# Graph attention and expert layer on one core: the routing of the first eight node tiles is interleaved with the last tile's output projection, and the gating is moved up to match

## The chip, the core and the metric

One NeuronCore of a Trainium2 chip runs the whole program. It has a matrix engine (TensorE, "PE" in the profile, whose weight loads stand in a row of their own, "PEld"), a vector engine (VectorE, "DVE"), a scalar engine (ScalarE, "ACT"), GpSimd ("POOL") and a queue engine (SyncE, "SP") that here only issues DMAs. The engines run their own instruction streams in order and wait for one another through semaphores. The metric is the device time of one launch in microseconds (us); less is better. Before the change the median of three runs is 1488.53 us (1487.29 to 1488.84).

## The reference, cut to what matters

The program takes 1250 nodes of 768 features and 20000 edges. A graph attention block comes first, an expert layer after it:

```python
x = x + gnn(layernorm(x))      # 3 attention layers of 4 heads; their outputs side by side: 1250 x 2304
                               # gnn ends with relu(node_emb @ W_out + b_out)
x = x + ffn(layernorm(x))

def ffn(xf):                                     # 8 experts, top 2, capacity int(1.2 * 1250 / 8) = 187
    logits = xf @ Wg
    scores, idx = top_k(logits, 2)
    weights = softmax(scores)
    for k in range(2):
        onehot = idx[:, k, None] == arange(8)
        pos = cumsum(onehot, axis=0) - 1         # place of each node in its expert's queue
        keep = pos_of_chosen < capacity
        ...                                      # gather rows, two matmuls with silu, scatter back
```

The place of a node in its expert's queue depends on every node ahead of it, so the routing needs the gates of all earlier nodes.

## The kernel before, in words

The nodes are cut into 10 tiles of 125 (`NT`, `T`). The part that the change touches begins when the attention heads are done, and is the output projection with the gating and routing that follow it.

The projection of one tile multiplies 18 chunks of 128 features (`k`) by `W_out`. Three chunks at a time make a "pair" (six pairs a tile; `n = 6 t + pair` counts them from 0 to 59). Each chunk is split in a high and a low part, so that a pair is 3 x 3 x 2 = 18 matmuls of 384 columns (L731). The supply of a pair runs over four engines with a ring of three buffers:

- SP loads the embedding chunk from memory (`EBs<-emb_t`, L406), once VectorE is done with the pair three before it.
- ScalarE makes the high part (`EBh`, L939), once the load is there and TensorE is done with the pair three before.
- VectorE makes the low part (`EBl`, L1322).
- TensorE multiplies; the last pair's matmuls signal that the tile's product is complete (`s_pj`).

Into this loop other work is woven, always at a fixed pair of a tile:

- VectorE, pair 2 of tile t: `rows_out(t - 1)` (L1299 to L1310) adds the residual to the product of tile t - 1, normalises the rows, and writes `y`. SP then stores `y` (L434), ahead of the first loads of the next tile in SP's order; the residual rows of a tile (`xr`, or `hsbuf`, L431) are loaded between pair 0's and pair 1's embedding chunks.
- TensorE, after pair 4 of tile t: six transposes of `y` of tile t - 1 (`gate_transposes`, L682).
- ScalarE: `y_store(t)` (L961) copies these transposes to `yT`. It stands in ScalarE's order behind `EBh` of pair 1 of the tile two later, `if n % PAIRS == 1 and n > 2 * PAIRS: y_store(n // PAIRS - 2)`. ScalarE runs ahead of TensorE, so this happens while TensorE is in pair 5 of the tile before. The last two stand behind the loop.
- TensorE, after pair 5 of tile t: `gate_logits(t - 1)` (L692), six products of `yT` with the gate weights, 8 columns wide, which wait for `y_store`.
- VectorE, pair 4 of tile t: `gate(t - 2)` (L1275 to L1284) takes the two best experts of each node and makes one-hot rows.
- TensorE, after pair 3 of tile 9: `expert_counts(0, 8)` (L702, L707), 36 small matmuls that count the queue places of the first eight tiles. `ROUTED` is 8.

Behind the loop VectorE runs `route(0, 8)` (L1336 to L1358): twelve small linked operations, then 16 pairs of one-hot rows (`ohs`, `oht`). Then come `rows_out(9)`, `gate(8)`, `gate(9)`, `route(8, 10)`, and the list of tokens (`tokI`, L1366), which GpSimd waits for to gather the experts' rows. On TensorE the loop is followed by `token_table(0, 8)` (L715), further counts, the transposes and logits of tile 9, and the rest of the counts and of the table.

The order on each engine is the order of the code; no scheduler moves anything.

Of the kernel before, what the change touches and what calls it, by code (L numbers as in the profile page):

```python
# [23 lines left out]
F32 = mybir.dt.float32  # L24
# [6 lines left out]
ALU = mybir.AluOpType  # L31
# [6 lines left out]
NT = N // T  # L38
# [8 lines left out]
PAIRS = HEADS_ALL // 2  # L47
# [16 lines left out]
TOPK = 2  # L64
# [7 lines left out]
def gnn_moe(nc, x, src, dst, W_ah, b_ah, Wl, a_src, a_dst, bl, W_out, b_out, Wg, W1, W2, out):  # L72
# [7 lines left out]
    with ExitStack() as ctx:  # L80
# [221 lines left out]
        ROUTED = NT - 2  # L302
# [206 lines left out]
        def _(pe):  # L509
# [176 lines left out]
            def gate_logits(t):  # L686
                pe.wait_ge(s_misc, 32)
                pe.wait_ge(s_yte, 2 * t + 2)
                if t >= 2:
                    pe.wait_ge(s_oh2, t - 1)  # L690
                for k in range(KT):
                    mm = pe.matmul(PS[0:T, 6 + t % 2, 0:EXPERTS], yT[t % 2][:, k, :], WgS[:, k, :],  # L692
                                   start=(k == 0), stop=(k == KT - 1))
                mm.then_inc(s_lg, 1)
# [23 lines left out]
            for n in range(NT * PAIRS):  # L718
                t, pair = divmod(n, PAIRS)
                if pair == 0 and t >= 2:  # L720
                    pe.wait_ge(s_pje, 2 * (t - 1))
                pe.wait_ge(s_ebl, n + 1)
                for q in range(3):
                    k = 3 * pair + q
                    if t == 0:
                        pe.wait_ge(s_wol, k + 1)
                    h, l = EBh[:, n % 3, q, :], EBl[:, n % 3, q, :]
                    for stationary, moving in ((h, Woh[k]), (h, Wol[:, k, :]), (l, Woh[k])):
                        for c in range(2):
                            last = k == LAYERS * KT - 1 and stationary is l  # L730
                            mm = pe.matmul(PS[0:T, 2 * (t % 2) + c, 0:HALF], stationary, moving[:, c * HALF:(c + 1) * HALF],  # L731
                                           start=(k == 0 and moving is Woh[k] and stationary is h), stop=last)
                            if last:
                                mm.then_inc(s_pj, 1)
                if k < LAYERS * KT - 1:
                    mm.then_inc(s_ec, 1)
                if pair == 3 and t == NT - 1:
                    pe.wait_ge(s_pje, 2 * (NT - 1))
                    expert_counts(0, ROUTED, 0, ROUTED)
                if pair == 4 and t >= 1:  # L740
                    gate_transposes(t - 1)
                if pair == 5 and t >= 1:
                    gate_logits(t - 1)
            token_table(0, ROUTED)
            expert_counts(ROUTED, NT, 0, ROUTED)
            gate_transposes(NT - 1)
# [278 lines left out]
        def _(v):  # L1025
# [246 lines left out]
            def gate(t):  # L1272

                v.wait_ge(s_lg, t + 1)
                link(v.tensor_copy(lg[:, t, :], PS[0:T, 6 + t % 2, 0:EXPERTS]))  # L1275
                link(v.max(top[:, t, :], lg[:, t, :]))
                link(v.max_index(tidx[:, t, :], top[:, t, :], lg[:, t, :]))
                link(v.tensor_copy(idxF[:, t, :], tidx[:, t, 0:TOPK]))
                for k in range(TOPK):

                    ins = v.tensor_scalar(ohp[:, t, k * EXPERTS:(k + 1) * EXPERTS], iota1[0:T, 0:EXPERTS], 1.0,
                                          idxF[:, t, k:k + 1], ALU.subtract, ALU.is_equal)
                link(ins)
                v.tensor_copy(oh2[:, t, :], ohp[:, t, :]).then_inc(s_oh2, 1)  # L1284
# [7 lines left out]
            def rows_out(t):  # L1292

                v.wait_ge(s_misc, 32)
                v.wait_ge(s_xr[t % 2], 16 * (t // 2 + 1))
                for c in range(2):
                    f = slice(c * HALF, (c + 1) * HALF)
                    v.wait_ge(s_pj, 2 * t + c + 1)
                    link(v.tensor_tensor(rr[c], PS[0:T, 2 * (t % 2) + c, 0:HALF], boB[0:T, f], ALU.add))  # L1299
                    v.scalar_tensor_tensor(out=x2[:, t, f], in0=rr[c], scalar=0.0, in1=xr[t % 2][:, f],  # L1300
                                           op0=ALU.max, op1=ALU.add).then_inc(s_pje, 1)
                    v.wait_ge(s_pje, 2 * t + c + 1)
                    link(v.bn_stats(st2[:, 6 * c:6 * c + 6], x2[:, t, f]))
                link(v.bn_aggr(mv2[:, 0:2], st2[:, :]))
                v.tensor_scalar(mv2[:, 2:3], mv2[:, 1:2], LN_EPS, None, ALU.add).then_inc(s_v2, 1)
                v.wait_ge(s_r2, t + 1)
                if t >= 2:
                    v.wait_ge(s_yd[t % 2], 16 * (t // 2))
                    v.wait_ge(s_yt, 2 * (t - 1))
                v.tensor_scalar(y[t % 2][:, :], x2[:, t, :], mv2[:, 0:1], rstd2[:, t:t + 1], ALU.subtract,  # L1310
                                ALU.mult).then_inc(s_y, 1)
                v.wait_ge(s_y, t + 1)

            def wout_low(k):
                v.wait_ge(s_woh, k + 1)
                v.tensor_tensor(Wol[:, k, :], Wo[:, k, :], Woh[k].bitcast(F32), ALU.subtract).then_inc(s_wol, 1)
            for n in range(NT * PAIRS):
                t = n // PAIRS
                if n == 0:
                    wout_low(0)  # L1320
                v.wait_ge(s_ebh, n + 1)
                v.tensor_tensor(EBl[:, n % 3, :, :], EBs[:, n % 3, :, :], EBh[:, n % 3, :, :].bitcast(F32),  # L1322
                                ALU.subtract).then_inc(s_ebl, 1)
                if n < PAIRS:
                    for k in range(max(1, 3 * n), 3 * n + 3):
                        wout_low(k)
                if n % PAIRS == 2 and t >= 1:
                    rows_out(t - 1)
                if n % PAIRS == 4 and t >= 2:
                    gate(t - 2)  # L1330

            def route(t0, t1):

                v.wait_ge(s_cum, 1 if t0 == 0 else 2)
                r = slice(t0, t1)
                link(v.tensor_tensor(ohp[:, r, :], ohp[:, r, :],  # L1336
                                     PS[0:T, 0, 16 * t0:16 * t1].rearrange("p (t e) -> p t e", e=16), ALU.mult))
                link(v.tensor_reduce(posk[:, r, :], ohp[:, r, :].rearrange("p t (k e) -> p t k e", k=TOPK), AX.X, ALU.add))
                v.tensor_scalar(keep[:, r, :], posk[:, r, :], float(CAP), None, ALU.is_lt)

                v.tensor_copy(rk[:, r, 0], posk[:, r, 0])
                link(v.tensor_scalar(rk[:, r, 1], posk[:, r, 1], float(CAP), None, ALU.add))

                v.tensor_scalar(tmpk[:, r, :], keep[:, r, :], -1000.0, 1001.0, ALU.mult, ALU.add)
                link(v.tensor_scalar(rsub[:, r, :], rk[:, r, :], float(T), None, ALU.is_ge))
                link(v.scalar_tensor_tensor(out=rsub[:, r, :], in0=rk[:, r, :], scalar=float(2 * T), in1=rsub[:, r, :],
                                            op0=ALU.is_ge, op1=ALU.add))
                link(v.scalar_tensor_tensor(out=rslot[:, r, :], in0=rsub[:, r, :], scalar=-float(T), in1=rk[:, r, :],
                                            op0=ALU.mult, op1=ALU.add))
                v.tensor_tensor(rslot[:, r, :], rslot[:, r, :], tmpk[:, r, :], ALU.add)  # L1350
                link(v.scalar_tensor_tensor(out=rtile[:, r, :], in0=idxF[:, r, :], scalar=float(RT), in1=rsub[:, r, :],
                                            op0=ALU.mult, op1=ALU.add))
                link(v.tensor_scalar(rtile[:, r, :], rtile[:, r, :], 1.0, None, ALU.add))

                for u in range(TOPK * t0, TOPK * t1):
                    t, k = divmod(u, TOPK)
                    v.tensor_scalar(ohs[:, u, :], iota1[0:T, 0:T], rslot[:, t, k:k + 1], None, ALU.is_equal)
                    v.tensor_scalar(oht[:, u, :], iota1[0:T, 0:EXPERTS * RT], rtile[:, t, k:k + 1], tokv[:, t:t + 1],  # L1358
                                    ALU.is_equal, ALU.mult).then_inc(s_tk, 1)
            route(0, ROUTED)  # L1360
            rows_out(NT - 1)
            gate(NT - 2)
            gate(NT - 1)
            route(ROUTED, NT)
            v.wait_ge(s_tku, 2)
            v.tensor_scalar(tokI[:, :], PS[0:T, 1, 0:EXPERTS * RT], float(N), None, ALU.add).then_inc(s_tok, 1)  # L1366

# [77 lines left out]
```

## Time and profile before

| what | value |
|---|---|
| time, median of three runs | 1488.53 us (1487.29 to 1488.84) |
| profiled execution, first to last instruction | 1489.8 us |
| TensorE busy | 1307.8 us (88%) |
| VectorE busy | 1098.4 us (74%) |
| ScalarE busy | 506.9 us (34%) |
| mean granted TensorE clock | 0.960 of full |
| output projection in the trace | from 996.1 to 1208.2 us |
| from its last matmul to the token list | 1208.2 to 1225.2 us |

The profile is of one execution; its span is the only time that it gives for itself. Rows are read as "start, duration, engine, line, operation, output<-inputs, count", and what stands in square brackets is the idle time of the engine before that row and what ended it. Durations of matmuls overlap, so that the distance from one start to the next is the cost.

### The profile page before, as it was taken

To read this page: it belongs to the slowest core of one execution; us is meant where nothing else is said; L and a number is where in the kernel's file an instruction comes from. 1 tells how busy PE (TensorE), PEld (TensorE's weight loads), DVE (VectorE), ACT (ScalarE), POOL (GpSimd) and SP (SyncE) were. 2 spreads that over 40 slices of the span, in tenths; PEclk is the share of its full clock that TensorE was granted. 3 is DMA by queue.
4 is the path that set the end of the run, shared out by engine and by line. 5 is a ranking of instruction groups with operands and counts; after the bars stand their busy time and mean duration, and the time that the engine had idled before them with its cause. 6 is when DMAs were issued, how large, how long until landed. Compare 5 with 4: busy or idle time off the path is not lost.

```text
span 1489.8 us, 20048 instructions
## 1 busy us (share of the span) xinstructions
PE 1307.8 (88%) x7017; PEld 1097.1 (74%) x7017; DVE 1098.4 (74%) x2456; ACT 506.9 (34%) x799; POOL 82.7 (6%) x90
## 2 busy tenths in 40 slices
PE   2799999999899979999999999999999967999900
PEld 1455666666455549999988999989999967999900
DVE  5699899999689799999998889865344464544323
ACT  6200233333111115454545554562111114554400
POOL 2300000000000000000000000000000002111041
PEclk9999999999999999999999999999999978999955
DMA  5300004021032431223231824124333327666255
GB/s 149 108 1 0 16 22 170 26 78 49 13 109 88 147 97 42 65 76 121 74 122 42 306 70 141 67 85 113 94 94 86 91 87 200 223 201 208 78 160 181
DMA packets 100008, 152.77 MB, mean 103 GB/s; under 512 B 36804, under 2 KB 66836, under 8 KB 99920
## 3 DMA queue, kind: packets, MB, share of 16 engines
q1 hardware_dynamic: 71548, 113.75, 24.8%
q10 hardware_dynamic: 18420, 20.74, 4.4%
q0 software_dynamic: 9952, 17.11, 4.1%
q8 instruction: 55, 0.90, 0.3%
q14 instruction: 33, 0.27, 0.1%
HBM read 111.35 MB, written 40.18 MB: 102 GB/s over the span
## 4 chain that ended last, share of the span: by engine, by line
PE 45%; DVE 19%; DMA 4%; issue 4%; POOL 2%; ACT 1%; POOLq 0%; DVEq 0%; ACTq 0%
PE PS L656 16%; PE PS L731 13%; DVE junk L1189 9%; DVE pr L1232 4%; PE PS L765 3%; PE PS L767 3%; PE PS L766 3%; DVE tt L1224 3%; POOL gg L503 2%; DMA gg<-expert_rows,rowI 1%; DMA asB<-logit_rows 1%; PE PS L759 1%; PE PS L642 1%; DMA expert_rows<-ye 1%; PE PS L603 1%
## 5 line engine op out<-in xcount | busy, mean ns | idle before, releaser
L656 PE MATMUL PS<-hs,pr 125*125 125x193 f32 x2400 | 406.6, 330 | 21.4 <-DVE pr L1232 15.3
L656 PEld LDWEIGHTS PS<-hs,pr 125*125 125x125 f32 x2400 | 394.2, 189 | 31.1 <-issue 16.1
L563 PE MATMUL PS<-W,x1T 128*125 128x384 f32 x720 | 257.1, 485 | 1.1 <-ACT hsbuf L843 0.6
L886 ACT ACTIVATE ex<-tt,as 125x1250 f32<-125x1250 f32 x120 | 158.0, 1344 | 117.7 <-DVE tt L1224 117.7
L1232 DVE SCALAR_TENSOR_TENSOR pr<-ex,CT 125x1250 f32<-125x1250 f32 x120 | 174.4, 1454 | 15.7 <-ACT ex L886 11.9
L1224 DVE SCALAR_TENSOR_TENSOR tt<-uB,as,vB 125x1250 f32<-125x1250 f32 x120 | 181.3, 1512 | 0.0
L563 PEld LDWEIGHTS PS<-W,x1T 128*125 128x125 f32 x720 | 133.2, 187 | 64.2 <-ACT hsbuf L843 1.2
L1189 DVE CUSTOM_DVE_ANT_0 junk<-asB,NEG 125x1250 bf16<-125x1250 f32 x120 | 168.3, 1453 | 12.6 <-DMA asB<-logit_rows 12.4
L580 PE MATMUL PS<-oh_dst,oh_src 128*125 128x417 f16 x600 | 131.9, 341 | 13.2 <-DVE oh_dst L1138 13.2
L580 PEld LDWEIGHTS PS<-oh_dst,oh_src 128*125 128x125 f16 x600 | 80.8, 136 | 77.5 <-issue 25.1
L539 PE MATMUL PS<-xnT,W 128*128 128x417 f32 (+1 forms) x216 | 95.9, 532 | 15.1 <-DMA W<-in_L_gnn_W_ah_dram 15.1
L1138 DVE TENSOR_SCALAR oh_dst<-iota,sorted 128x1251 f16<-128x1251 f16 x200 | 108.4, 542 | 0.0
L1322 DVE TENSOR_TENSOR EBl<-EBs,EBh 128x375 fp32r<-128x375 f32 x60 | 32.9, 550 | 99.9 <-ACT EBh L939 99.6
L854 ACT ACTIVATE cnt<-PS 125x1251 int16<-125x1251 f32 x50 | 60.8, 1216 | 116.0 <-PE PS L580 116.0
L731 PE MATMUL PS<-Wol,EBh 128*125 128x384 f32 x360 | 93.0, 340 | 0.0
L939 ACT ACTIVATE EBh<-EBs 128x375 fp32r<-128x375 f32 x60 | 31.2, 521 | 152.5 <-PE PS L731 96.7
L843 ACT ACTIVATE hsbuf<-PS 125x384 f32<-125x384 f32 x60 | 29.5, 491 | 146.3 <-PE PS L563 145.9
L765 PE MATMUL PS<-XgTh,W1h 128*128 128x376 f32 x192 | 64.9, 338 | 1.2 <-DVE XgTl L1388 1.2
L731 PEld LDWEIGHTS PS<-Wol,EBh 128*125 128x125 f32 x360 | 65.6, 187 | 0.0
L767 PE MATMUL PS<-XgTh,W1l 128*128 128x376 f32 x192 | 64.6, 337 | 0.0
L766 PE MATMUL PS<-XgTl,W1h 128*128 128x376 f32 x192 | 64.4, 335 | 0.0
L551 PEld LDWEIGHTS PS<-put,pick 125*128 125x128 f16 x320 | 28.0, 97 | 44.6 <-issue 27.3
(196 smaller groups left out, 1761.3 us busy)
## 6 DMA issues: line engine op xcount, KB each, us to landing
W1s<-in_L_ffn_W_dram SPq DMA_DIRECT2D x8, 1536.0 KB, 8.5
h_rows<-hsbuf ACTq DMA_DIRECT2D x60, 187.5 KB
hs<-h_rows SPq DMA_DIRECT2D x12, 937.5 KB
emb_t<-embT SPq DMA_DIRECT2D x6, 1875.0 KB, 13.4
EBs<-emb_t SPq DMA_DIRECT2D x60, 187.5 KB, 3.9
expert_rows<-ye ACTq DMA_DIRECT2D x24, 375.0 KB
asB<-logit_rows SPq DMA_DIRECT2D x12, 625.0 KB, 5.1
uB<-uv_rows SPq DMA_DIRECT2D x12, 625.0 KB
```

What stands on the lines that cost most here:

```text
L563: mm = pe.matmul(PS[0:T, 6 + i % 2, 0:HALF], x1T[:, k, t * T:(t + 1) * T], W[b][:, k, c * HALF:(c + 1) * HALF], start=(k == 0), stop=(k == ...
L580: mm = pe.matmul(PS[0:T, 3 * (g % 2) + c, 0:CHUNK], oh_src[b][:, :], oh_dst[b][:, c * CHUNK:(c + 1) * CHUNK], start=(q == 0), stop=(q == G ...
L656: mm = pe.matmul(PS[0:T, b, r * 256:r * 256 + CP], pr[u % DEPTH][:, dt * T:(dt + 1) * T], hs[head % 2][:, st, :], start=(st == 0 and r == ...
L731: mm = pe.matmul(PS[0:T, 2 * (t % 2) + c, 0:HALF], stationary, moving[:, c * HALF:(c + 1) * HALF], start=(k == 0 and moving is Woh[k] and ...
L765: pe.matmul(out_, wh, xh, start=first, stop=False)
L766: pe.matmul(out_, wh, xl, start=False, stop=False)
L767: return pe.matmul(out_, wl, xh, start=False, stop=last)
L886: act.activation(ex[u % DEPTH][:, :], tt[u % DEPTH][:, :], ACT.Exp, bias=as2[:, u:u + 1]).then_inc(s_ex, 1)
L1138: v.tensor_scalar(oh_dst[b][:, :], iota1[:, :], sorted_[:, ds(col + ST, 1)], None, ALU.is_equal).then_inc(s_oh, 1)
L1189: v.tensor_tensor_reduce(junk[n % 2][:, :], asB[j % 2][0:T, :], NEG[:, dt, :], 1.0, -3.0e38, ALU.add, ALU.max, mx_all[:, dt, j:j + 1]).the ...
L1224: v.scalar_tensor_tensor(out=tt[u % DEPTH][:, :], in0=uB[head % 2][0:T, :], scalar=as8[:, u:u + 1], in1=vB[head % 2][0:T, :], op0=ALU.add, ...
L1232: v.scalar_tensor_tensor(out=pr[u % DEPTH][:, :], in0=ex[u % DEPTH][:, :], scalar=3.0e38, in1=CTf[:, st * CW:st * CW + N], op0=ALU.min, op ...
```

## The change

Five places are edited. On TensorE, `gate_logits(t - 1)` no longer follows the last matmul of pair 5, but the twelfth of its eighteen, and `expert_counts(0, 8)` follows pair 2 of tile 9 and not pair 3. On VectorE, `gate(t - 2)` stands at pair 1 of tile t and not at pair 4; `route(0, 8)` is cut in two, its linked operations standing at pair 3 of tile 9, its one-hot rows half at pair 4 and half at pair 5; and `gate(8)` stands ahead of `rows_out(9)`. The order on ScalarE and SP is as before, and so is what is computed.

```diff
@@ TensorE
                             if last:
                                 mm.then_inc(s_pj, 1)
+                    if pair == 5 and t >= 1 and q == 1:
+                        gate_logits(t - 1)
                 if k < LAYERS * KT - 1:
                     mm.then_inc(s_ec, 1)
-                if pair == 3 and t == NT - 1:
+                if pair == 2 and t == NT - 1:
                     pe.wait_ge(s_pje, 2 * (NT - 1))
                     expert_counts(0, ROUTED, 0, ROUTED)
                 if pair == 4 and t >= 1:
                     gate_transposes(t - 1)
-                if pair == 5 and t >= 1:
-                    gate_logits(t - 1)
@@ VectorE
+            def route(t0, t1):
...
+            def route_onehots(u0, u1):
...
                 if n % PAIRS == 2 and t >= 1:
                     rows_out(t - 1)
-                if n % PAIRS == 4 and t >= 2:
+                if n % PAIRS == 1 and t >= 2:
                     gate(t - 2)
...
-            route(0, ROUTED)
+                if t == NT - 1 and n % PAIRS == 3:
+                    route(0, ROUTED)
+                if t == NT - 1 and n % PAIRS >= 4:
+                    u0 = (n % PAIRS - 4) * TOPK * ROUTED // 2
+                    route_onehots(u0, u0 + TOPK * ROUTED // 2)
+
+            gate(NT - 2)
             rows_out(NT - 1)
-            gate(NT - 2)
             gate(NT - 1)
             route(ROUTED, NT)
+            route_onehots(TOPK * ROUTED, TOPK * NT)
```

On TensorE, at the end of each of the tiles 1 to 8 (L731 are matmuls of the projection, `WgS,yT` the gate logits; `x2` and `x6` count matmuls):

```order
 L731 MATMUL PS<-Wol,EBh 125x384 x2
 L731 MATMUL PS<-Woh_c,EBl 125x384 x2
-L731 MATMUL PS<-Woh_c,EBh 125x384 x2
-L731 MATMUL PS<-Wol,EBh 125x384 x2
-L731 MATMUL PS<-Woh_c,EBl 125x384 x2
 L692 MATMUL PS<-WgS,yT 125x8 x6
+L731 MATMUL PS<-Woh_c,EBh 125x384 x2
+L731 MATMUL PS<-Wol,EBh 125x384 x2
+L731 MATMUL PS<-Woh_c,EBl 125x384 x2
```

The six logit products, and the wait of the first of them, now stand ahead of six projection matmuls of their tile, the last of which signal the tile's product.

On VectorE, from `y` of tile 7 to `rows_out(8)`, before (`lg` to `oh` is one gate):

```order
L1310 TENSOR_SCALAR y<-x,mv,rstd 125x768
L1322 TENSOR_TENSOR EBl<-EBs,EBh 128x375 x2
L1275 COPY lg<-PS 125x8
L1276 MAX top<-lg 125x8
L1277 MAX_INDEX tidx<-top,lg 125x8
L1278 CAST idxF<-tidx 125x2
L1281 TENSOR_SCALAR ohp<-iota,idxF 125x8 x2
L1284 CAST oh<-ohp 125x16
L1322 TENSOR_TENSOR EBl<-EBs,EBh 128x375 x4
L1299 TENSOR_TENSOR hsbuf<-PS,boB 125x384
```

The same place after the change (L1351 is now the line of `EBl`):

```order
L1310 TENSOR_SCALAR y<-x,mv,rstd 125x768
L1351 TENSOR_TENSOR EBl<-EBs,EBh 128x375 x5
L1275 COPY lg<-PS 125x8
L1276 MAX top<-lg 125x8
L1277 MAX_INDEX tidx<-top,lg 125x8
L1278 CAST idxF<-tidx 125x2
L1281 TENSOR_SCALAR ohp<-iota,idxF 125x8 x2
L1284 CAST oh<-ohp 125x16
L1351 TENSOR_TENSOR EBl<-EBs,EBh 128x375
L1299 TENSOR_TENSOR hsbuf<-PS,boB 125x384
```

The gate has moved three low parts later in the list, and is now of the tile one later: it stands right ahead of the low part of pair 2.

On VectorE at the end of the loop, before, the end of the one-hot rows and what follows:

```order
L1357 TENSOR_SCALAR ohs<-iota,rslot 125x125
L1358 TENSOR_SCALAR oht<-iota,rtile,tokv 125x24
L1299 TENSOR_TENSOR hsbuf<-PS,boB 125x384
L1300 SCALAR_TENSOR_TENSOR x<-hsbuf 125x384
L1303 BN_STATS st<-x 125x6
```

And after:

```order
L1343 TENSOR_SCALAR ohs<-iota,rslot 125x125
L1344 TENSOR_SCALAR oht<-iota,rtile,tokv 125x24
L1275 COPY lg<-PS 125x8
L1276 MAX top<-lg 125x8
L1277 MAX_INDEX tidx<-top,lg 125x8
L1278 CAST idxF<-tidx 125x2
L1281 TENSOR_SCALAR ohp<-iota,idxF 125x8 x2
L1284 CAST oh<-ohp 125x16
L1299 TENSOR_TENSOR hsbuf<-PS,boB 125x384
```

One gate, that of tile 8, has come between the one-hot rows and `rows_out(9)`.

## Rows read from the trace of the kernel before

**Rows 1.** One tile's stretch: busy PE, PEld, DVE, ACT, POOL; clock; DMA share; GB/s
```profile
1143.00:1164.00 21.00, 21.00 (x128) 20.97 (x127) 8.80 (x23) 3.85 (x8) 0.55 (x1) 1.00 0.36 93
```

**Rows 2.** Chain that ended last, tile 7: start, us, what
```profile
1161.06 3.16 PE PS L731 x18
1164.22 1.21 PE PS L692 x12
```

**Rows 3.** Timeline of TensorE's weight loads, tile 8's last pair
```profile
1183.73 0.36 PEld L731 LDWEIGHTS PS<-Woh_c,EBh 128*125 128x125 f32 x2
...
1184.79 1.45 PEld L692 LDWEIGHTS PS<-WgS,yT 128*125 128x125 f32 x12
```

**Rows 4.** Timeline of ScalarE, tiles 7 and 8
```profile
1164.32 0.52 ACT L939 ACTIVATE EBh<-EBs 128x375 fp32r<-128x375 f32 x1 [1.73 <-PE PS L731]
...
1182.21 0.52 ACT L939 ACTIVATE EBh<-EBs 128x375 fp32r<-128x375 f32 x1 [3.40 <-DMA EBs<-emb_t]
1182.63 0.84 ACT L961 ACTIVATE yT<-PS 128x375 f32<-128x375 f32 x2
```

**Rows 5.** Timeline of SP's queue, tiles 7 and 8
```profile
1170.66 0.27 SPq L434 DMA_DIRECT2D y_rows<-y  x1
...
1173.11 13.60 SPq L406 DMA_DIRECT2D EBs<-emb_t  x5
```

**Rows 6.** Stretches of one us: DMA share and GB/s in the last two columns
```profile
1170.00:1171.00 1.00, 1.00 (x8) 1.00 (x7) 0.96 (x2) 0.00 (x0) 0.00 (x0) 1.00 0.00 0
...
1183.00:1184.00 1.00, 1.00 (x8) 1.00 (x7) 0.31 (x1) 0.47 (x2) 0.00 (x0) 1.00 0.00 0
```

**Rows 7.** Timelines of weight loads and ScalarE, tile 1
```profile
1037.39 0.36 PEld L731 LDWEIGHTS PS<-Woh_c,EBh 128*125 128x125 f32 x2
...
1038.56 1.38 PEld L692 LDWEIGHTS PS<-WgS,yT 128*125 128x125 f32 x12
...
1019.28 0.52 ACT L939 ACTIVATE EBh<-EBs 128x375 fp32r<-128x375 f32 x1 [2.52 <-PE PS L731]
...
1037.60 0.84 ACT L961 ACTIVATE yT<-PS 128x375 f32<-128x375 f32 x2
```

**Rows 8.** Timeline of tile 9: counts, and VectorE's first one-hot row
```profile
1196.57 0.55 DVE L1322 TENSOR_TENSOR EBl<-EBs,EBh 128x375 fp32r<-128x375 f32 x1 [1.26 <-ACT EBh L939]
...
1198.73 0.13 PEld L707 LDWEIGHTS PS<-oh,tri 125*125 125x125 f16 x1
...
1200.94 0.30 PEld L731 LDWEIGHTS PS<-Woh_c,EBh 128*125 128x125 f32 x2
...
1203.36 0.26 DVE L1357 TENSOR_SCALAR ohs<-iota,rslot 125x125 f16<-125x125 f16 x1
```

**Rows 9.** Timeline of the end of the loop and behind it
```profile
1206.79 0.36 PEld L731 LDWEIGHTS PS<-Woh_c,EBh 128*125 128x125 f32 x2
...
1208.02 1.37 PE L692 MATMUL PS<-WgS,yT 128*125 128x8 f32 x12
...
1208.21 0.40 SPq L420 DMA_DIRECT2D W1s<-in_L_ffn_W_dram  x1
...
1209.12 0.55 DVE L1299 TENSOR_TENSOR hsbuf<-PS,boB 125x384 f32<-125x384 f32 x1
...
1219.29 0.17 DVE L1275 COPY lg<-PS 125x8 f32<-125x8 f32 x1 [3.39 <-PE PS L692]
...
1220.57 0.17 DVE L1284 CAST oh<-ohp 125x16 f16<-125x16 f32 x1
```

**Rows 10.** Stretches around pauses of TensorE; granted clock is the third column from the end
```profile
1012.30:1014.20 1.90, 0.00 (x0) 0.00 (x0) 1.62 (x3) 1.90 (x4) 0.00 (x0) 1.00 0.34 128
1014.40:1017.70 3.30, 3.30 (x11) 3.30 (x11) 2.44 (x4) 1.10 (x3) 0.00 (x0) 0.50 0.38 94
995.00:996.00 1.00, 0.00 (x0) 0.00 (x0) 0.53 (x2) 1.00 (x4) 0.00 (x0) 1.00 0.08 16
```

**Rows 11.** Chain that ended last, tile 0 behind the first of these pauses
```profile
1014.24 20.74 PE PS L731 x108
```

More of the change, by code:

```diff
@@ L1316, in wout_low @@
                 v.tensor_tensor(Wol[:, k, :], Wo[:, k, :], Woh[k].bitcast(F32), ALU.subtract).then_inc(s_wol, 1)
[L1317 to L1328, printed above, removed]
-                if n % PAIRS == 4 and t >= 2:
-                    gate(t - 2)
             def route(t0, t1):
@@ L1353, in route @@
                 link(v.tensor_scalar(rtile[:, r, :], rtile[:, r, :], 1.0, None, ALU.add))
-                for u in range(TOPK * t0, TOPK * t1):
+            def route_onehots(u0, u1):
+                for u in range(u0, u1):
                     t, k = divmod(u, TOPK)
@@ L1359, in route @@
                                     ALU.is_equal, ALU.mult).then_inc(s_tk, 1)
-            route(0, ROUTED)
+            for n in range(NT * PAIRS):
+                t = n // PAIRS
+                if n == 0:
+                    wout_low(0)
+                v.wait_ge(s_ebh, n + 1)
+                v.tensor_tensor(EBl[:, n % 3, :, :], EBs[:, n % 3, :, :], EBh[:, n % 3, :, :].bitcast(F32),
+                                ALU.subtract).then_inc(s_ebl, 1)
+                if n < PAIRS:
+                    for k in range(max(1, 3 * n), 3 * n + 3):
+                        wout_low(k)
+                if n % PAIRS == 2 and t >= 1:
+                    rows_out(t - 1)
+                if n % PAIRS == 1 and t >= 2:
+                    gate(t - 2)
+                if t == NT - 1 and n % PAIRS == 3:
[4 more added lines that the diff above has]
+            gate(NT - 2)
             rows_out(NT - 1)
-            gate(NT - 2)
             gate(NT - 1)
             route(ROUTED, NT)
+            route_onehots(TOPK * ROUTED, TOPK * NT)
             v.wait_ge(s_tku, 2)
```

## The prediction

> **What bounds the kernel now.** I read the stretches first: in one tile of the projection TensorE is busy 21.00 of 21.00 us at full clock, VectorE 8.80 and ScalarE 3.85 [rows 1]. In this loop only what TensorE does, or waits for, costs time, and each microsecond that it waits is paid in full. Then the chain that ended last: it stays on TensorE through the tiles, 3.16 us for a pair of 18 matmuls and 1.21 us for the gate logits of one tile [rows 2]. The chain names no other engine there, so moving VectorE's routing inside the loop can gain nothing by itself. Then I looked at how close the loop's other engines run, by their timelines [rows 3 to 5]. The logits need `yT`, which ScalarE writes behind the high part of pair 1 of the tile two later. That high part waited 3.40 us for its load and began at 1182.21; the two copies to `yT` began at 1182.63 and took 0.84, to 1183.47 [rows 4]. The logits' first weight load came at 1184.79 [rows 3]. So there were about 1.2 us to spare, and no wait shows.
>
> Why is that load late? SP issued it at 1173.11 and it landed at about 1182.15, 9 us later; ahead of it in the same queue stand the store of `y`, issued at 1170.66 once `rows_out` was through, a load of pair 0 and the residual rows [rows 5]. Before that store DMA is idle, and behind the landing it is idle again [rows 6]. So this is one burst, which begins with the store of `y`, and the store hangs on `rows_out`, which hangs on the end of the tile's product: the high part of pair 2 began at 1164.32, once the product was complete [rows 4], the store 6.34 us later, the copies to `yT` ended 19.15 us later.
>
> **The change part by part.** Name E the start of the high part of pair 2 (1164.32 for tile 7), which follows the tile's last matmul.
>
> *The logits' new place.* They are due six matmuls earlier, when the second chunk of pair 5 is done: the next weight load behind it started at 1183.73 for tile 8 [rows 3]. `yT` is ready for it at E + 19.27: the 19.15 above, and 0.12 for the signal, taken from tile 1, where the copies ended at 1037.60 + 0.84 = 1038.44 and the logits' weights began to load at 1038.56, at the latest they could [rows 7]. The same sum in tile 1 is 1038.56 - 1019.28 = 19.28 from its E [rows 7], so the distance holds at both ends of the loop.
>
> When will TensorE be there? Before, E + 19.41 for tile 8 (1183.73 - 1164.32), and in that stretch stand the 1.21 us of the previous tile's logits. Now those logits come ahead of the end of the product, and so ahead of E. What is left between E and the new place is 19.41 - 1.21 = 18.20 us. TensorE will be there at E + 18.20 and wait until E + 19.27: 1.07 us. Put otherwise, the logits now delay the product, the product delays `rows_out`, that delays the burst, and the copies come later by the same 1.21 us, while the place where they are needed has moved 1.06 us forward. The 1.2 us to spare do not cover both.
>
> The wait comes in each of tiles 1 to 8. In tile 1 nothing ahead has moved: `yT` is there at 1038.56 and the place at 1037.39 [rows 7], 1.17 us. Tiles 2 to 8 pay 1.07 each, 7.49. Tile 9's copies stand behind ScalarE's loop and wait for no load, so it pays nothing. The sum is 8.66 us, and since the load hangs on E and not on the clock, each tile's wait pushes the next tile's load along and the waits add up. Behind the waiting logits TensorE holds six matmuls of the same tile, and with them the product. Bounds: nothing (except tile 1's 1.17), if the load were not pushed; 1.17 in every tile, 9.4, if the distance were that of tile 1 throughout. I take the middle path's 8.66, since the tile rows give it.
>
> The Trainium skill, page "DMA: Bandwidth & Descriptors", section "Anatomy of one DMA — SWDGE (gpsimd) path", puts a DMA at a fixed 2.0 us plus its bytes at 436 GB/s, an estimate of 2.4 us for this load of 187.5 KB. By that it would land well ahead of its use and the change would cost only what the end of the loop does, 1489.2 us in all. The trace shows 9 us for the same load, on SP's queue and with others ahead of it, and the measurement decides.
>
> *The gate at pair 1.* It waits for the logits of the tile just before and stands ahead of the low part of pair 2. It needs some 1.45 us (1219.29 to the end of its last row at 1220.74) [rows 9], and the logits are through 1.05 us of matmuls ahead of the end of the product; `EBl` of pair 2 needs first the end of the product and a high part of 0.52 [rows 4]. So the gate is done as that becomes due: nothing, or up to 0.4 us on `rows_out` a tile, which would lengthen the wait above by as much. I take nothing.
>
> *Counts and routing in tile 9.* VectorE now waits in `route` for the counts with the low part of pair 4 behind it, which TensorE needs. From the counts' first weight load to the first one-hot row are 1203.36 - 1198.73 = 4.63 us [rows 8]; there the low part follows, 0.55 [rows 8], so it is ready 5.2 after that load. TensorE is busy with the counts for 2.21 (1200.94 - 1198.73) [rows 8] and with pair 3 for 3.16 [rows 2], 5.4 in all. It just fits. I take nothing; the bound is 0.55, a low part that comes a whole row late. The one-hot rows lie beside pairs 4 and 5.
>
> *The end of the loop.* Before, `rows_out(9)` began at 1209.12, held by the one-hot rows, though the product was complete at 1208.21, when SP's load that waits for it went out [rows 9]. That delay of 0.9 us goes. But the logits of tile 8 now run from 1206.79, take 0.17 for weights and the 1.37 of their row [rows 9], and end at 1208.33; `gate(8)` ahead of `rows_out` takes 1.45 more, to 1209.8. The product itself is complete at 1208.2 + 1.2 = 1209.4, so the gate is late next: + 0.68 us. Moving `gate(8)` here saves nothing later, because VectorE idled 3.39 us for tile 9's logits [rows 9] and the gate had its place in that idle time. Bounds: - 0.9 to + 1.2.
>
> The sum is 8.66 + 0.68 = 9.3 us. The profiled execution spans 1489.8 us and gives no other time for itself; the median of the runs, 1488.53, is 1.3 below it. The changed kernel should profile at 1499.1 and run at 1497.9.
>
> **The rivals.**
>
> *The clock falls.* TensorE stood still from 1012.30 to 1014.20, and from 1014.40 to 1017.70 the granted clock was 0.50, the lower level of 1.2 GHz; the pause of 995.00 to 996.00 left it at 1.00 [rows 10]. A wait of 1.07 alone is like the latter. But twelve matmuls of 8 columns stand right behind it, and no row shows such a pair. One fall costs 20.74 - 6 x 3.16 = 1.8 us [rows 2, 11]. If every second tile fell, 7.1 us more; a late TensorE waits less in the tile that follows, up to 1.07, so that four falls cost 2.8 net. Times 1500.7 to 1505.0.
>
> *The load is not pushed.* If the burst has slack that the queue order hides, the load of pair 1 lands by its issue, which stays where it is, and `yT` is ready at 1183.59, ahead of 1183.73 [rows 3, 4]. Then only tile 1 waits: 1.17 + 0.68, 1490.4. For it: SP issued it 2.45 us behind the store, not straight behind [rows 5]. Against it: the landing 9 us after the issue, and the same 19.28 us in tile 1, whose loop had no logits ahead of it. The page's figure above would speak for it. A half push, some 0.5 us a tile, gives 1494.
>
> *The other side: the delay behind the loop decides.* If `yT` were early enough everywhere, with tile 1's load as well, and the gate of tile 8 fitted under the last six matmuls, 1.05 us, then `rows_out(9)` would begin with its product and the 0.9 us would be gained: 1487.6. This decides once the logits of tile 8 and their gate end before the product does. Against it stand all of [rows 7] and the 1.45 of the gate.
>
> **How the numbers follow.** 0.68 for the forecast, 0.17 for the falling clock, 0.11 for the load that is not or half pushed, 0.04 for the other side. What a measurement here can tell from no change is about 0.2%, 3.0 us, so slower means above 1491.5. The forecast and the clock lie above, and so does half of the third case; 0.05 of the third and 0.03 of the last fall within; 0.01 is left for faster. I widen that to 0.88, 0.10 and 0.02. The range runs from 1494.0, the half push, to 1502.5, past four net falls; outside lie the not pushed load, the other side, and the worst of the clock.
>
> **What would show it.** In the changed profile: waits of TensorE for ScalarE's `yT`, eight of them and about 1.1 us each, where there were none; the tile period, E to E, at 22.0 us and not 20.9; the high part of pair 1 still waiting for its load, landing 17.9 us behind E; `rows_out(9)` straight behind `gate(8)`, about 0.4 us after its product; VectorE's idle time ahead of `gate(9)` longer by the gate's length. Right by luck it would be if the waits are absent and the time comes from a clock of 0.5 in the loop. Wrong it would be if the period stays at 20.9, which says that the load is not tied to the product.

## The result, and the profile after

The changed kernel takes 1497.63 us, the median of six runs (1494.97 to 1501.71), beside 1488.68 us for the kernel before (1484.77 to 1492.02, six runs). The ratio is 1.0066, with a 95% interval of 1.0046 to 1.0086: slower by 9.8 us (6.8 to 12.8); the two medians differ by 8.95. The forecast was slower by 9.4. The profiled execution of the changed kernel spans 1496.9 us, that of before 1489.8.

First the waits of the changed kernel in tiles 1 to 8, from 1018 to 1195 us, those of TensorE's weight loads: who waited for what, us in total, times, longest.

```profile
PEld PS L692 <- issue: 6.7, 7, 1.2
```

It is the only row of this list, and for the same stretch the kernel before has none. The waits are at the first weight load of the gate logits. (An eighth, of 1.0 us, stands behind the loop at tile 9's logits, in both kernels.) The profile names "issue" as what ended them, that is, it found no event; which event it was is read from the times. TensorE's weight loads after the change, the logits of tiles 1, 2, 3, 7 and 8 (these answer to [rows 3, 7]):

```profile
1036.75 1.38 PEld L692 LDWEIGHTS PS<-WgS,yT 128*125 128x125 f32 x12 [1.18 <-issue]
...
1058.73 1.39 PEld L692 LDWEIGHTS PS<-WgS,yT 128*125 128x125 f32 x12 [1.14 <-issue]
...
1081.60 1.38 PEld L692 LDWEIGHTS PS<-WgS,yT 128*125 128x125 f32 x12 [0.47 <-issue]
...
1169.33 1.43 PEld L692 LDWEIGHTS PS<-WgS,yT 128*125 128x125 f32 x12
...
1191.31 1.38 PEld L692 LDWEIGHTS PS<-WgS,yT 128*125 128x125 f32 x12 [1.09 <-issue]
```

And ScalarE after the change, from the end of tile 7's product to the copies, and the same place a tile later (these answer to [rows 4]):

```profile
1172.11 0.52 ACT L939 ACTIVATE EBh<-EBs 128x375 fp32r<-128x375 f32 x1 [2.85 <-PE PS L731]
...
1189.98 0.52 ACT L939 ACTIVATE EBh<-EBs 128x375 fp32r<-128x375 f32 x1 [3.19 <-DMA EBs<-emb_t]
1190.40 0.84 ACT L961 ACTIVATE yT<-PS 128x375 f32<-128x375 f32 x2
...
1194.52 0.52 ACT L939 ACTIVATE EBh<-EBs 128x375 fp32r<-128x375 f32 x1 [3.28 <-PE PS L731]
...
1198.73 0.52 ACT L939 ACTIVATE EBh<-EBs 128x375 fp32r<-128x375 f32 x1 [3.69 <-PE PS L731]
```

With E = 1172.11, TensorE reached the logits of tile 8 at 1191.31 - 1.09 = 1190.22, E + 18.11. The copies ended at 1190.40 + 0.84 = 1191.24, E + 19.13, and the weight load began 0.07 later. So the wait is for `yT`, though the profile doesn't say so, and the copies stand behind a high part that waited 3.19 us for its load. SP's queue shows what the load hangs on (answers to [rows 5]):

```profile
1178.45 0.27 SPq L434 DMA_DIRECT2D y_rows<-y  x1
...
1179.44 1.24 SPq L431 DMA_DIRECT2D hsbuf<-in_x_dram  x1
1180.72 15.29 SPq L406 DMA_DIRECT2D EBs<-emb_t  x5
```

The store of `y` goes out at E + 6.34 and the load behind it 2.27 later; in the kernel before it was E + 6.34 and 2.45. The row between them is the load of the residual rows. The whole burst has moved with E, which is what the forecast rested on.

The starts E of tiles 0 to 8 are now 1017.45, 1039.47, 1062.37, 1084.34, 1106.17, 1127.93, 1150.15, 1172.11 and 1194.52: 22.13 us a tile on average, against 20.9. The tile of 22.90 leads to what the main case left out. The rows are stretches of the changed kernel: busy time of PE, PEld, DVE, ACT, POOL, then granted clock, DMA share and GB/s.

```profile
1060.20:1063.50 3.30, 3.30 (x12) 3.30 (x12) 1.87 (x10) 0.52 (x1) 0.00 (x0) 0.50 0.11 32
1149.00:1152.00 3.00, 3.00 (x11) 3.00 (x10) 2.07 (x8) 0.52 (x1) 0.00 (x0) 0.50 0.03 7
1193.40:1196.60 3.20, 3.20 (x12) 3.20 (x11) 2.27 (x8) 0.52 (x1) 0.00 (x0) 0.50 0.00 0
```

Behind the logits of tiles 2, 6 and 8 the granted clock fell to 0.50, the level of 1.2 GHz, for a little over 3 us each. In the kernel before it stood at 1.00 from 1018 to 1205 us throughout.

Last the end of the loop, VectorE's rows with SP's load of `W1s`, which waits for the complete product (answers to [rows 8, 9]):

```profile
1209.27 0.55 DVE L1351 TENSOR_TENSOR EBl<-EBs,EBh 128x375 fp32r<-128x375 f32 x1
...
1217.42 0.17 DVE L1275 COPY lg<-PS 125x8 f32<-125x8 f32 x1 [1.38 <-PE PS L692]
...
1218.57 0.40 SPq L420 DMA_DIRECT2D W1s<-in_L_ffn_W_dram  x1
...
1218.71 0.17 DVE L1284 CAST oh<-ohp 125x16 f16<-125x16 f32 x1
1218.82 0.56 DVE L1299 TENSOR_TENSOR hsbuf<-PS,boB 125x384 f32<-125x384 f32 x1
...
1229.07 0.17 DVE L1275 COPY lg<-PS 125x8 f32<-125x8 f32 x1 [4.95 <-PE PS L692]
```

The product is complete at 1218.57, the gate of tile 8 holds VectorE until 1218.8, and `rows_out(9)` follows at 1218.82. Then VectorE is idle for 4.95 us ahead of `gate(9)`, where it was 3.39: the gate that was moved has left its own length there.

From tile 0's E to `rows_out(9)` the changed kernel takes 1218.82 - 1017.45 = 201.37 us, the kernel before 1209.12 - 1019.28 = 189.84 [rows 7, 9]: 11.5 more. The spans differ by only 7.1, because the two executions differ by 4.4 the other way outside this stretch: 1.8 ahead of it, where nothing was edited, and 2.6 behind it, in the expert layer (the token list stands at 1225.16 and 1234.94, 16.0 and 16.1 us behind `rows_out(9)`). The runs' 9.8 lies between.

### The profile page after: what moved, and what is told of

The parts are those of the page before. It is cut to its first block, busy times and chain, and to the rows that moved or that the text cites. A ratio compares the mean times of both kernels' runs of the same rounds, so it can differ in the third digit from the quotient of the medians.

```text
span 1496.9 us, 20049 instructions
## 1 busy us (share of the span) xinstructions
PE 1314.5 (88%) x7017; PEld 1102.7 (74%) x7017; DVE 1098.2 (73%) x2456; ACT 507.0 (34%) x799; POOL 84.2 (6%) x90
## 4 chain that ended last, share of the span: by engine, by line
PE 41%; DVE 19%; DMA 6%; issue 4%; POOL 2%; ACT 1%; SPq 0%; POOLq 0%; DVEq 0%; ACTq 0%
PE PS L656 16%; PE PS L731 10%; DVE junk L1189 9%; DVE pr L1232 4%; PE PS L765 3%; PE PS L767 3%; PE PS L766 3%; DVE tt L1224 3%; DMA EBs<-emb_t 2%; POOL gg L503 2%; DMA gg<-expert_rows,rowI 1%; DMA asB<-logit_rows 1%; PE PS L642 1%; PE PS L692 1%; PE PS L759 1%
## 5 line engine op out<-in xcount | busy, mean ns | idle before, releaser
L656 PEld LDWEIGHTS PS<-hs,pr 125*125 125x125 f32 x2400 | 394.3, 189 | 31.1 <-issue 16.1
L1351 DVE TENSOR_TENSOR EBl<-EBs,EBh 128x375 fp32r<-128x375 f32 x60 | 32.8, 550 | 93.2 <-ACT EBh L939 92.9
L731 PE MATMUL PS<-Wol,EBh 128*125 128x384 f32 x360 | 94.7, 345 | 0.0
L731 PEld LDWEIGHTS PS<-Wol,EBh 128*125 128x125 f32 x360 | 67.0, 190 | 0.0
L1092 DVE TENSOR_SCALAR pick<-iota,slot,local 125x128 f16<-125x128 f16 x160 | 62.2, 388 | 0.0
## 6 DMA issues: line engine op xcount, KB each, us to landing
h_rows<-hsbuf ACTq DMA_DIRECT2D x60, 187.5 KB
EBs<-emb_t SPq DMA_DIRECT2D x60, 187.5 KB, 3.9
```

Source lines behind the costliest of these rows:

```text
L656: mm = pe.matmul(PS[0:T, b, r * 256:r * 256 + CP], pr[u % DEPTH][:, dt * T:(dt + 1) * T], hs[head % 2][:, st, :], start=(st == 0 and r == ...
```

## The experiments

The theory: the copies to `yT` hang on the pair-1 load, the load on the end of the product, and the logits, now inside the product, close a loop that costs about 1 us a tile. The rivals: the gate's new place or the routing cost it, or the clock does.

**The copies ahead of the load (e1).** The change as it is, and on ScalarE `yT` is copied one pair earlier, ahead of the high part that waits for the load:

```diff
-                if n % PAIRS == 1 and n > 2 * PAIRS:
+                if n % PAIRS == 0 and n >= 2 * PAIRS:
                     y_store(n // PAIRS - 2)
```

> The changed kernel, with ScalarE's copies of the transposes (y_store) put one pair earlier in its order, ahead of the high part that waits for its load. Theory (the logits wait for copies that stand behind a late load): the copies come 1.3 us behind the transposes, before the twelfth matmul of pair 5, and no tile waits; the tile period is 20.9 us, and only the end of the loop is left, +0.7 us on the kernel before: about 1489.4. Rival (the time is lost in tile 9 and behind the loop, by the counts, the split routing and the gate ahead of rows_out): nothing changes, about 1497.6. Second rival (the logits in the middle of a pair slow the matmuls by themselves): also about 1497.

Measured: 1489.76 us, ratio to the kernel before 1.0006 (0.9991 to 1.002). ScalarE, then TensorE's weight loads, at the end of tile 8, then `rows_out(9)` on VectorE:

```profile
1179.43 0.86 ACT L961 ACTIVATE yT<-PS 128x375 f32<-128x375 f32 x2 [1.49 <-PE PS L682]
1181.09 0.52 ACT L939 ACTIVATE EBh<-EBs 128x375 fp32r<-128x375 f32 x1 [0.80 <-DMA EBs<-emb_t]
1184.29 0.52 ACT L939 ACTIVATE EBh<-EBs 128x375 fp32r<-128x375 f32 x1 [2.68 <-PE PS L731]
...
1181.13 0.36 PEld L731 LDWEIGHTS PS<-Woh_c,EBl 128*125 128x125 f32 x2
1181.48 1.46 PEld L692 LDWEIGHTS PS<-WgS,yT 128*125 128x125 f32 x12
...
1207.52 0.56 DVE L1299 TENSOR_TENSOR hsbuf<-PS,boB 125x384 f32<-125x384 f32 x1
```

The copies end 1.19 us ahead of the logits, no logits of tiles 1 to 8 wait, the period is 20.90, and in these tiles the clock doesn't fall. The logits' place among the matmuls, the gate's place, the routing and the order at the end of the loop are all those of the change, so by themselves they are not what costs the 9.8 us.

**A shorter burst (e2).** The change as it is, with the copies where they were, but the residual rows, 375 KB that stand between pair 0's and pair 1's load, are loaded three pairs later:

```diff
-                if pair == 0:
+                if pair == 3:
```

> The changed kernel, with the load of the residual rows moved from pair 0 to pair 3 in SP's order, so that it no longer stands between the stores of y and the load of pair 1. ScalarE's order is that of the changed kernel. Theory (the load is late because it is last in a burst that begins with the store of y): it lands 2 us or more earlier, the copies are ready by about E + 17, ahead of E + 18.2, and no tile waits: about 1489.4. Rival (the load's own length after its issue decides, or a fixed distance): it lands as before, eight waits of 1.1 us stay, about 1497.6.

Measured: 1490.0 us, ratio 1.0008 (0.9996 to 1.0021). SP's queue, then ScalarE:

```profile
1171.33 0.27 SPq L434 DMA_DIRECT2D y_rows<-y  x1
1171.92 7.80 SPq L406 DMA_DIRECT2D EBs<-emb_t  x4
1179.76 0.39 SPq L431 DMA_DIRECT2D hsbuf<-in_x_dram  x1
...
1181.07 0.52 ACT L939 ACTIVATE EBh<-EBs 128x375 fp32r<-128x375 f32 x1 [2.33 <-PE PS L731]
1181.50 0.84 ACT L961 ACTIVATE yT<-PS 128x375 f32<-128x375 f32 x2
```

The copies begin 1181.50 - 1171.33 = 10.2 us behind the store here, and 9.8 to 9.9 in the other tiles, instead of 1190.40 - 1178.45 = 11.95 in the change, and the high part ahead of them now waits for TensorE and no longer for its load. The waits are gone. So the second link is shown too: the load is late because of what stands ahead of it in SP's order behind the store. Of the 2 us, 1.2 are SP's own time: the residual load held SP for 1.24 us (1179.44 in the change), and without it SP began pair 1's load at 1172.43, 1.10 us behind the store and not 2.27. The rest, 0.6 to 0.9 us or more, is on the queue. The Trainium skill, page "DMA: Bandwidth & Descriptors", section "Queues, rings and completion order", says that each DMA engine takes the descriptors of one queue in their order; the trace agrees as far as that rest goes, but it doesn't tell such an order from transfers that share the engines.

**The logits alone (e3).** The kernel before, with only `gate_logits` moved ahead of the last six matmuls:

```diff
+                    if pair == 5 and t >= 1 and q == 1:
+                        gate_logits(t - 1)
...
-                if pair == 5 and t >= 1:
-                    gate_logits(t - 1)
```

> The kernel before, with only the logits moved ahead of the last six matmuls of pair 5; gates, counts and routing as before. Theory: the same eight waits of about 1.07 us as in the changed kernel (8.66 us), and at the end of the loop +0.3 us, since the product of tile 9 ends 1.2 us later and the one-hot rows hold it only 0.9: about 1497.7, and a tile period of 22.0 us. Rival (the loss is in tile 9): 1489.

Measured: 1499.38 us, ratio 1.0068 (1.0046 to 1.009), as much as the whole change. Its waits from 1015 to 1215, and a stretch of tile 2:

```profile
PEld PS L692 <- issue: 6.6, 7, 1.2
```

```profile
1059.60:1062.60 3.00, 3.00 (x11) 3.00 (x11) 2.76 (x6) 0.07 (x1) 0.00 (x0) 0.50 0.25 64
```

Seven waits again (here tile 3 has none), a period of (1191.71 - 1015.16) / 8 = 22.07 us, and falls of the clock like those of the change, two in this execution. One edit carries the whole cost.

**The gates alone (e4).** The kernel before, with only `gate(t - 2)` moved from pair 4 to pair 1:

```diff
-                if n % PAIRS == 4 and t >= 2:
+                if n % PAIRS == 1 and t >= 2:
                     gate(t - 2)
```

> The kernel before, with only the gates moved from pair 4 to pair 1; the logits stay behind pair 5. Theory: the gate waits on VectorE for logits that end 1.2 us after the product, with the low part of pair 2 and rows_out behind it, so that rows_out begins about 2.2 us later after the product, the burst with it, and the copies are ready at E + 21.5 where TensorE needs them at E + 20.5: seven waits of about 1.0 us in tiles 2 to 8, about 1495.7, period 21.9 us. Rival (the load does not hang on rows_out): no wait, 1488.7.

Measured: 1491.52 us, ratio 1.0023 (1.0012 to 1.0035); the expectation was too high by 4.2. The waits, and VectorE behind the logits of tile 2, whose weights began to load at 1056.43:

```profile
PEld PS L692 <- issue: 3.4, 7, 0.8
```

```profile
1057.94 0.17 DVE L1275 COPY lg<-PS 125x8 f32<-125x8 f32 x1 [1.79 <-PE PS L692]
...
1059.22 0.17 DVE L1284 CAST oh<-ohp 125x16 f16<-125x16 f32 x1
1059.31 0.54 DVE L1322 TENSOR_TENSOR EBl<-EBs,EBh 128x375 fp32r<-128x375 f32 x1
1059.77 0.55 DVE L1299 TENSOR_TENSOR hsbuf<-PS,boB 125x384 f32<-125x384 f32 x1
```

With the logits at their old place the gate does cost: `rows_out` starts 3.34 us behind the logits' weight load, where it was 1.45. Of these 1.89 us, 1.2 were to spare, and 0.7 remain; the waits average 3.4 / 7 = 0.5. In the change itself the store goes out at the same E + 6.34 as before, so there the logits' new place hides the gate. The two edits belong together, and their costs don't add.

**A late product without the change (e5, e6).** The kernel before, whose first addition of `rows_out` is done two or four times more in tiles 0 to 7 (only spends time on VectorE, ahead of the store):

```diff
+                    for _ in range(2 if c == 0 and t < NT - 2 else 0):     # e6: 4
+                        link(v.tensor_tensor(rr[c], PS[0:T, 2 * (t % 2) + c, 0:HALF], boB[0:T, f], ALU.add))
```

> The kernel before, with the first addition of rows_out repeated two times more in tiles 0 to 7, so that y and its store come 2 x 0.59 = 1.2 us later after the product; order and place of everything else as before. Theory (the load hangs on rows_out, and the logits had 1.2 us to spare in tiles 2 to 8 and nothing in tile 1): tile 1 waits 1.2 us more, the others 0 to 0.1: 1.2 to 1.9 us in all, about 1490. Rival (the loss comes from the logits' own place, not from the load): no wait, 1488.5.

> The same with four repeats, 2.36 us. Theory: tiles 2 to 8 wait 2.36 - 1.20 = 1.16 us each for their copies though the logits are where they were before, tile 1 2.5: 10.5 us, and what falls of the clock add: 1499 to 1503, with a few falls of the granted clock right behind the logits as in the changed kernel. Rival: no wait, 1488.5.

Measured: e5 1489.51 us, ratio 1.0 (0.9991 to 1.001); e6 1497.64 us, ratio 1.005 (1.0034 to 1.0067). TensorE's logits of tile 1 in e5, the only ones of the loop that wait there; then the waits of e6:

```profile
1036.54 0.18 PEld L692 LDWEIGHTS PS<-WgS,yT 128*125 128x125 f32 x1 [1.20 <-issue]
```

```profile
PEld PS L692 <- issue: 5.4, 8, 1.9
```

A store that comes 1.2 us later costs nothing in tiles 2 to 8, one that comes 2.4 us later costs in every tile: that is the 1.2 us to spare, measured. But e6 waits 1.95 in tile 1 and then 0.40 to 0.61, where 1.16 each was expected. The reason is where the wait stands. In e6 it stands behind the product: TensorE is late for the next tile by as much, the load isn't, and so the next wait is shorter by the last one. From tile 2 on any two successive waits add up to 0.95 to 1.04, a little under the 1.16 that each alone should have had. (In tile 1 the late copies held up ScalarE's next high part, to 1038.44, and the burst moved with it, so its 1.95 doesn't enter.) In the change the wait stands ahead of the product, E moves with it, the load with E, and each wait is paid in full. The waits of e4 stand behind the product too, but there the gate hangs on the waiting logits and the store on the gate: it goes out at E + 8.31 behind tile 1, which didn't wait, and at E + 8.89 behind tile 2's wait of 0.81. So the load is pushed there as well, and why its waits average 0.5 and not 0.7 isn't shown.

**The clock (e7, e9).** e7 is e6 with TensorE's wait behind pair 5 and the logits six matmuls behind it; e9 is the kernel before with e5's repeats, the wait placed as in the change, and the logits at their old place, so that wide matmuls follow the pause:

```diff
+                    if pair == 5 and t >= 1 and q == 1:        # e9
+                        pe.wait_ge(s_yte, 2 * t)
```

> The kernel of the four repeats, with the wait left behind pair 5 and the logits moved six matmuls of 384 columns behind it, into the next tile's first pair, for tiles 0 to 7. The pause is then followed by broad matmuls. Theory on the clock (it falls because twelve matmuls of 8 columns stand right behind the pause): the same pauses of 1.2 us, no fall of the clock in tiles 2 to 8, about 1499. Rival (a pause of 1.2 us is enough by itself): as many falls as with the logits right behind.

> The kernel before, with two repeats of the first addition of rows_out (1.2 us, tiles 0 to 7) and the wait for the copies put ahead of the last six matmuls of pair 5, the logits staying behind them. The product then hangs on the wait, as in the changed kernel, and the pauses keep their length: copies at E + 20.45, TensorE there at E + 19.41, 1.0 us in each of eight tiles (tile 1 about 2.3), 9.6 us in all, 1498 to 1499. Theory on the clock (it falls because twelve matmuls of 8 columns stand right behind the pause): six matmuls of 384 columns stand behind these pauses, and the granted clock does not fall in tiles 2 to 8, mean clock 0.960. Rival (the pause alone does it): two or three falls in eight tiles, as in the changed kernel and with the logits alone moved, mean clock 0.957.

Measured: e7 1495.11 us, ratio 1.0038 (1.0023 to 1.0053); e9 1498.85 us, ratio 1.0081 (1.0066 to 1.0095). The waits of e7, then of e9:

```profile
PEld PS L731 <- ACT yT L965: 5.2, 7, 2.0
```

```profile
PEld PS L731 <- ACT yT L963: 7.8, 7, 2.5
```

With a plain wait in front the profile names the releaser: ScalarE's `yT`. In e7 no clock fall shows, but apart from the 1.97 of tile 1 its pauses are 0.31 to 0.76 us, shorter than those ahead of the change's falls (0.90 to 1.14). With them its time is 3.9 us under the expected 1499, and it decides little. In e6 the falls that were expected don't show either, though in tile 1 the twelve narrow matmuls stand right behind a pause of 1.95 us:

```profile
1038.67 1.38 PEld L692 LDWEIGHTS PS<-WgS,yT 128*125 128x125 f32 x12 [1.95 <-issue]
```

```profile
1039.00:1040.00 1.00, 1.00 (x12) 1.00 (x11) 1.00 (x2) 0.00 (x0) 0.00 (x0) 1.00 0.37 68
```

In e9 the pause of tile 1 is 2.48 us, and the clock falls behind it; those of tiles 3 to 8 are 0.69 to 1.06, and none of them is followed by a fall:

```profile
1038.11 0.29 PEld L731 LDWEIGHTS PS<-Woh_c,EBh 128*125 128x125 f32 x2 [2.48 <-ACT yT L963]
```

```profile
1040.70:1043.60 2.90, 2.90 (x10) 2.90 (x10) 2.73 (x6) 0.00 (x0) 0.00 (x0) 0.50 0.26 66
```

That speaks for the narrow logits behind the pause as a part of the falls, e6's tile 1 against it. Neither shows it: the mean granted clock of e9's four runs is 0.956 to 0.959, as low as the change's 0.954 to 0.960, and only one execution of each is profiled, in e6 and e9 the shortest of its runs. What makes the clock fall stays open.

**Only the end of the loop (e8, e10).** The kernel before, with the counts behind pair 2 of tile 9, `gate(7)` at pair 2 of that tile and the routing split as in the change, but the logits behind pair 5 and `gate(8)` behind `rows_out(9)`; e10 has e1's copies on top:

```diff
-                if pair == 3 and t == NT - 1:
+                if pair == 2 and t == NT - 1:
...
-                if n % PAIRS == 4 and t >= 2:
+                if n % PAIRS == (2 if t == NT - 1 else 4) and t >= 2:
                     gate(t - 2)
```

> Only the interleaving of tile 9: counts behind pair 2, the gate of tile 7 behind pair 2 of tile 9 (the other gates at pair 4), the split routing at pairs 3 to 5; the logits stay behind pair 5 and gate(8) behind rows_out(9), as before. Theory: no wait in tiles 1 to 8, and rows_out(9) starts with its product, at E + 23.0 of tile 8 and not at E + 23.9: 0.9 us faster than before, 1487.6, too little for the times to show but plain in the trace. Rival (VectorE is late with the low parts of pairs 4 and 5 once routing stands ahead of them): TensorE waits in tile 9 and nothing is gained, 1488.5 or more.

> The interleaving of tile 9 alone, as in the run before of it, with ScalarE's copies of the transposes one pair earlier besides. Theory: the copies had 1.2 us to spare in that kernel, so that putting them earlier gives nothing: no wait in tiles 1 to 8, rows_out(9) at E + 22.9, and 1 us or a little more below before, about 1487. The pause of TensorE behind the loop is 2.2 us and not 3.2, so that in some executions the clock should still be full when the transposes of tile 9 begin, which saves up to 2 us there. Rival (the 2.4 us by which the medians differed in that run came from elsewhere): 1488.5.

Measured: e8 1486.86 us, ratio 0.9977 (0.9967 to 0.9987); e10 1485.57 us, ratio 0.9987 (0.9979 to 0.9996). The start E of tile 8 on ScalarE and `rows_out(9)` on VectorE in e8, then TensorE's transposes of tile 9:

```profile
1184.70 0.52 ACT L939 ACTIVATE EBh<-EBs 128x375 fp32r<-128x375 f32 x1 [1.66 <-PE PS L731]
...
1207.62 0.56 DVE L1299 TENSOR_TENSOR hsbuf<-PS,boB 125x384 f32<-125x384 f32 x1 [1.16 <-PE PS L731]
```

```profile
1212.97 1.51 PE L682 MATMUL PS<-ident,y 125*128 125x125 f32 x6 [2.24 <-DVE y L1310]
```

`rows_out(9)` now waits for its product and nothing else, 22.92 us behind E of tile 8 in both, where it was 1209.12 - 1185.22 = 23.90 [rows 9]. The E of that and the transposes in the kernel before:

```profile
1185.22 0.52 ACT L939 ACTIVATE EBh<-EBs 128x375 fp32r<-128x375 f32 x1 [1.75 <-PE PS L731]
...
1214.46 1.51 PE L682 MATMUL PS<-ident,y 125*128 125x125 f32 x6 [3.21 <-DVE y L1310]
```

That gains 1.0 us, and this version is faster than both kernels. e8's ratio says 3.4 us (1.9 to 4.9), more than the 1.0 that its trace explains; e10's says 1.9 (0.6 to 3.1). The shorter pause ahead of the transposes, 2.24 us and not 3.21, gave nothing in these executions: they take 1.51 us as before. The mean granted clock of e8's runs averages 0.9615, that of the kernel before beside them 0.9600; whether the rest of e8's gain lies there isn't shown.

## Why the prediction was right

The forecast was 1497.9 and the time is 1497.63; its mechanism is the one that e1, e2 and e3 show. Point by point:

- *The wait at the logits.* Eight waits were forecast, and seven are there, each for `yT`. For tile 8 the forecast was TensorE at E + 18.20 and `yT` at E + 19.27; the trace has 18.11 and 19.20 (the 19.13 and 0.07). The sum is 6.7 instead of 8.66, in seven waits. Tiles 3 and 7 account for most of that: the clock fell around the E ahead of them, TensorE reached the logits at E + 18.76 in tile 3 (1081.60 - 0.47 - 1062.37) and at E + 19.18 in tile 7 (1169.33 - 1150.15), and waited 0.47 and not at all. The other six average 1.04.
- *The load is pushed along.* The rival without a push is excluded by the period, and by the load that lands at 17.9 us behind E (1189.98 - 1172.11), as named beforehand. Only the 1.2 us to spare looked like slack, and e5 shows them to be exactly that.
- *The end of the loop.* Forecast + 0.68. In e1 and e2, which end as the change does but without a fall of the clock, `rows_out(9)` stands 23.23 and 23.24 us behind E, and the logits' 1.21 come ahead of E now: 23.23 + 1.21 - 23.90 = + 0.54. In the change itself it is E + 24.30, because the third fall made a pair of tile 9 cost 4.21 us (1194.52 to 1198.73) instead of 3.16.
- *The edits costed at nothing.* They cost nothing. The store's distance from E is unchanged; the low part of pair 4 was done at 1209.82, and no wait of TensorE shows for it.
- *The clock.* This rival, at 0.17, came true in part. Three falls in eight tiles, where it had one in two. The stretch grew by 11.5 us; waits of 6.7 and an end of 0.54 make 7.2, so 4.3 are left for the three falls. A late TensorE gave about 1.6 of it back through the shorter waits of tiles 3 and 7 (1.04 - 0.47, and 1.04), as the rival had it; net that is 2.7. So the close agreement owes something to luck: the main case left these falls out, and 4.4 us by which the two profiled executions differ elsewhere hide them in the span.
- *The other side.* The 0.9 us behind the loop can be had, as e8 shows, with the logits left behind the product and the gate behind `rows_out(9)`; other ways to it were not run.

## What to carry to other kernels

An operation with slack at its old place can have none six instructions earlier, and if it then stands ahead of the event that releases its own input, the wait is paid in every round and the slack never comes back. Before moving work forward into a loop, follow its input back to what starts it, and see on which side of that event the wait will stand; behind it, successive waits share their cost (e6), ahead of it they add (the change). What looked like one change was several: the part at the end of the loop was worth keeping, and one edit cost it all back.

## What the runs showed of the chip that was not expected

TensorE's granted clock fell to 0.50 behind pauses of 0.9 to 1.2 us, each followed by twelve matmuls of 8 columns, in three of eight tiles of the changed kernel and in two of eight of e3; pauses of 0.69 to 1.06 us followed by matmuls of 384 columns in six tiles of e9 were not followed by one, and one of 2.48 us was. One of 1.95 us followed by the twelve narrow matmuls, in e6, was not. And a load of 187.5 KB landed 9 us after its issue behind other transfers of its queue; with a load of 375 KB taken out from ahead of it, the high part that needs it began about 2 us earlier behind the store, 1.2 us of it because SP issued the load sooner.
